# Recurrent stage by position over all 128 images: the rotation folded into weights per position, single steps on VectorE

### What does this kernel compute?

```python
u = inputs @ Wi.T + bi                       # 64 -> 2 * 128
u_c = complex(u[..., :n], u[..., n:])
params = exp(params_log); nu, theta, gamma = params
# the log-step scan computes, for each image and channel,
#   x[t] = exp(-nu + 1j * theta) * x[t - 1] + u_c[t]
y = concatenate([real(x * gamma), imag(x * gamma)], -1)
return y @ Wo.T + bo
```

### What does the change do?

The stage no longer goes by blocks of images. It first normalizes and transposes all eight blocks, and stores the features (f32, twice, on partitions 0 to 63 and 64 to 127) in the order position, image. For each of the 64 positions, ScalarE and VectorE make a table of turned weights: weights times cosine, plus turned weights times sine. TensorE projects the 128 images of a position with that position's weights, so that the projection and the rotation are one matmul. VectorE then makes one recurrence step per position: 256 columns, the real and imaginary parts of 128 images. TensorE projects out with the turned output weights, and adds the residual in the same sum, by half an identity over both copies of the features. Positions go in eight groups of eight; the rings of tables and the two halves of v_in let the engines work on different groups. Rows of H are now in the order position, image, so that the last stage stores its result in two DMAs per block, with 64 contiguous floats (256 bytes) a piece where there were 512 (2 KB). Core of the diff:

```diff
...
+        KG = TILES
+        GROUPS = SEQ // KG
+        T_RING = 4 * KG
+        T = sb("T", [N, T_RING, 2, 2, D])
+        win = sb("win", [P, SEQ, N])
+        h2T = sb("h2T", [P, SEQ, 2, IMAGES // 2])
+        v_in = [sb(f"v_in{i}", [N, KG // 2, 2, IMAGES]) for i in range(2)]
+        ys = [sb(f"ys{i}", [N, KG, 2, IMAGES]) for i in range(2)]
-        decay = sb("decay_c", [N, IMG, SEQ])
...
                 def features_in(b):
                     pe.wait_ge(q["h2_ready"], b + 1)
+                    if b >= 2:
+                        pe.wait_ge(q["h2T_ready"], b - 1)
+                    hold(pe, core.passed)
+                    ps = (ps_T, ps_w)[b % 2]
+                    for t in range(TILES):
+                        for i in range(2):
+                            last = nc.tensor.matmul(ps[i * D:(i + 1) * D, t * P:(t + 1) * P],
+                                                    h2[:, t, :], ident[:], start=True, stop=True)
+                    last.then_inc(q["h2T_ps"], 1)
+                def input_weights(g):
+                    pe.wait_ge(q["table_ready"], KG * (g + 1))
+                    if g > 0:
+                        pe.wait_ge(q["win_ready"], 2 * g)
+                    else:
+                        pe.wait_ge(q["h2T_ready"], NBLK)
+                    hold(pe, core.passed)
+                    for kk in range(KG):
+                        k = g * KG + kk
+                        last = nc.tensor.transpose(ps_w[:, kk * P:(kk + 1) * P],
+                                                   T[:, k % T_RING, 0].rearrange("n p d -> n (p d)"), ident[:])
+                        if kk in (KG // 2 - 1, KG - 1):
+                            last.then_inc(q["table_ps"], 1)
+                def project_in(g, h):
+                    n = 2 * g + h
+                    pe.wait_ge(q["win_ready"], n + 1)
+                    if n > 0:
+                        pe.wait_ge(q["v_in_ready"], KG * n)
+                    for kk in range(KG // 2):
+                        k = g * KG + h * (KG // 2) + kk
+                        for part in range(2):
+                            rows = slice(part * D, (part + 1) * D)
+                            last = nc.tensor.matmul(ps_v[part][:, kk * IMAGES:(kk + 1) * IMAGES], win[rows, k, :],
+                                                    h2T[rows, k].rearrange("p r t -> p (r t)"),
+                                                    start=True, stop=True)
+                    last.then_inc(q["v_in_ps"], 1)
+                def project_out(g, h):
+                    if h == 0 and g >= 2:
+                        pe.wait_ge(q["z3_ready"], g - 1)
+                    for kk in range(h * (KG // 2), (h + 1) * (KG // 2)):
+                        k = g * KG + kk
+                        nc.tensor.matmul(ps_y[g % 2][:, kk, :], h2T[:, k].rearrange("p r t -> p (r t)"),
+                                         half_id[:], start=True, stop=False)
+                        pe.wait_ge(q["ys_ready"], k + 1)
+                        for part in range(2):
+                            last = nc.tensor.matmul(ps_y[g % 2][:, kk, :], ys[g % 2][:, kk, part, :],
+                                                    T[:, k % T_RING, 1, part, :], start=False, stop=part == 1)
+                    if h == 1:
+                        last.then_inc(q["y3_ps"], 1)
+                def result_features(g):
+                    pe.wait_ge(q["h3_ready"], g + 1)
+                    if g > 0:
+                        pe.wait_ge(q["h3_stored"], g)
                     hold(pe, core.passed)
                     for t in range(TILES):
+                        last = nc.tensor.transpose(ps_T[0:D, t * P:(t + 1) * P], H[:, g * TILES + t, :], ident[:])
                     last.then_inc(q["h3T_ps"], 1)
...
+                for b in range(NBLK):
+                    features_in(b)
+                input_weights(0)
+                project_in(0, 0)
+                project_in(0, 1)
+                for g in range(GROUPS + 2):
+                    if g + 1 < GROUPS:
+                        input_weights(g + 1)
+                    if g >= 2:
+                        result_features(g - 2)
+                    if g + 1 < GROUPS:
+                        project_in(g + 1, 0)
+                    if g < GROUPS:
+                        project_out(g, 0)
+                    if g + 1 < GROUPS:
+                        project_in(g + 1, 1)
+                    if g < GROUPS:
+                        project_out(g, 1)
...
+                def features(b):
                     act.wait_ge(q["h2T_ps"], b + 1)
+                    ps = (ps_T, ps_w)[b % 2]
+                    nc.scalar.copy(h2T[:, :, :, b * TILES:(b + 1) * TILES].rearrange("p s r t -> p t r s"),
+                                   ps[:].rearrange("p (t r s) -> p t r s", t=TILES, r=2)
+                                   ).then_inc(q["h2T_ready"], 1)
+                def table_cos(g, lo=0, hi=KG):
+                    if g >= 4 and lo == 0:
+                        act.wait_ge(q["y3_ps"], g - 3)
+                        act.wait_ge(q["table_ps"], 2 * (g - 3))
+                    for kk in range(lo, hi):
+                        k = g * KG + kk
+                        nc.scalar.activation(T[:, k % T_RING].rearrange("n o p d -> n (o p d)"),
+                                             ab[:].rearrange("n o p d -> n (o p d)"), ACT.Copy,
+                                             scale=cos[:, k:k + 1]).then_inc(q["table_cos"], 1)
+                def input_weights(g):
+                    for h in range(2):
+                        act.wait_ge(q["table_ps"], 2 * g + h + 1)
+                        lo = g * KG + h * (KG // 2)
+                        nc.scalar.copy(win[:, lo:lo + KG // 2, :].rearrange("p k n -> p (k n)"),
+                                       ps_w[:, h * HALF:(h + 1) * HALF]).then_inc(q["win_ready"], 1)
+                def inputs(g, h):
+                    act.wait_ge(q["v_in_ps"], 2 * g + h + 1)
+                    if g > 0:
+                        act.wait_ge(q["ys_ready"], (g - 1) * KG + (h + 1) * (KG // 2))
+                    for kk in range(KG // 2):
+                        k = g * KG + h * (KG // 2) + kk
+                        for part in range(2):
+                            nc.scalar.activation(v_in[h][:, kk, part, :], ps_v[part][:, kk * IMAGES:(kk + 1) * IMAGES],
+                                                 ACT.Identity, bias=vb[:, part, k:k + 1]).then_inc(q["v_in_ready"], 1)
...
+                root2(1)
+                features(0)
+                act.wait_ge(q["rec_angle"], 1)
+                nc.scalar.activation(sin[:], red[:], ACT.Sin).then_inc(q["rec_trig"], 1)
+                nc.scalar.activation(cos[:], wrap[:], ACT.Sin).then_inc(q["rec_trig"], 1)
+                for b in range(1, NBLK):
+                    if b + 1 < NBLK:
+                        root2(b + 1)
+                    features(b)
+                    if b == 3:
+                        act.wait_ge(q["rec_trig"], 2)
+                        act.wait_ge(q["rec_prep"], PREP_AB)
+                        table_cos(0)
+                    if b == 5:
+                        table_cos(1)
+                input_weights(0)
+                act.wait_ge(q["rec_prep"], PREP_BIAS)
+                inputs(0, 0)
+                inputs(0, 1)
+                table_cos(2)
+                for g in range(GROUPS + 2):
+                    if g + 1 < GROUPS:
+                        input_weights(g + 1)
+                    if g >= 2:
+                        high(g - 2)
+                    for h in range(2):
+                        if g + 1 < GROUPS:
+                            inputs(g + 1, h)
+                        if g + 3 < GROUPS:
+                            table_cos(g + 3, h * (KG // 2), (h + 1) * (KG // 2))
+                    if 1 <= g <= GROUPS:
+                        root3(g - 1)
...
                 def divide2(s, b):
                     dve.wait_ge(q["root2"], b + 1)
+                    if b > 0:
+                        dve.wait_ge(q["h2T_ps"], b)
+                    norm2[b % 2].divide(nc, s, h2[:]).then_inc(q["h2_ready"], 1)
...
+                def table(k):
+                    dve.wait_ge(q["table_cos"], k + 1)
+                    t = T[:, k % T_RING].rearrange("n o p d -> n (o p d)")
+                    v.scalar_tensor_tensor(t, turned[:].rearrange("n o p d -> n (o p d)"), sin[:, k:k + 1], t,
+                                           ALU.mult, ALU.add).then_inc(q["table_ready"], 1)
+                def step(k):
+                    g, kk = divmod(k, KG)
+                    dve.wait_ge(q["v_in_ready"], 2 * (k + 1))
+                    if kk == 0 and g >= 2:
+                        dve.wait_ge(q["y3_ps"], g - 1)
+                    if k > 0:
+                        dve.wait_ge(q["ys_ready"], k)
+                        before = ys[(k - 1) // KG % 2][:, (k - 1) % KG]
+                    else:
```

(206 more changed lines are left out.)

98 lines of the change are left out of this document (21 added, 77 removed).

### Where does the old version spend its time?

One profiled execution on the slowest core, in us unless ns is written; L12 is line 12 of the kernel. 1 busy time (PEld: TensorE's weight loads), 2 busy tenths in 40 slices (PEclk: granted clock), 3 DMA queues, 4 the chain that ended last, 5 costly groups with the idle time before them and its releaser, 6 DMA issues. The chain is left out here.

```text
span 4954.7 us, 59814 instructions
## 1 busy us (share of the span) xinstructions
PE 4454.1 (90%) x19845; PEld 2178.1 (44%) x19845; DVE 4413.3 (89%) x12275; ACT 4054.5 (82%) x2624; POOL 356.1 (7%) x345
## 2 busy tenths in 40 slices
PE   4559999999999999999999999999999999533698
PEld 2324444444444444444444444444444444233354
DVE  6679999999999999999999999999999998577577
ACT  2249999999999999999999999999999999411011
POOL 0000000000000000000000000000000000112011
PEclk9999999999999999999999999999999999755799
DMA  5256667666766676667666766676667666100465
GB/s 129 75 126 160 156 158 176 154 158 159 172 162 159 155 176 160 159 161 177 158 156 160 175 164 156 157 178 159 157 160 173 157 159 160 33 0 0 150 246 182
DMA packets 229768, 739.54 MB, mean 149 GB/s; under 512 B 25249, under 2 KB 59378, under 8 KB 220114
## 3 DMA queue, kind: packets, MB, share of 16 engines
q1 hardware_dynamic: 205010, 649.20, 49.9%
q0 software_dynamic: 24192, 86.00, 10.5%
q10 hardware_dynamic: 256, 0.52, 0.1%
HBM read 698.92 MB, written 70.26 MB: 155 GB/s over the span
## 5 line engine op out<-in xcount | busy, mean ns | idle before, releaser
L903 PE MATMUL acc<-weight,table 128*128 128x512 f32 x7680 | 3392.6, 596 | 22.4 <-ACT weight L988 22.4
L1032 DVE TENSOR_TENSOR weight<-tile_a,tile_b 128x2048 f32<-128x2048 f32 x960 | 2212.8, 2305 | 132.9 <-DMA tile_a<-sT_all 61.0
L903 PEld LDWEIGHTS acc<-weight,table 128*128 128x128 f32 x7680 | 1436.2, 190 | 1701.1 <-issue 1643.7
L981 ACT ACTIVATE weight<-weight 128x2048 f32<-128x2048 f32 x960 | 1823.4, 1899 | 57.6 <-DVE weight L1032 55.2
L988 ACT ACTIVATE weight<-weight 128x2048 f32<-128x2048 f32 x960 | 1821.3, 1897 | 0.0
L903 PE MATMUL acc<-moved,table 128*128 128x512 f32 x512 | 230.3, 593 | 0.2 <-ACT moved L988 0.2
L1767 DVE SCALAR_TENSOR_TENSOR gated<-ps_h,nb,gateB 128x1024 f32<-128x1024 f32 x128 | 158.5, 1279 | 76.3 <-PE ps_h L1619 66.0
L1045 DVE MATCH_REPLACE8 rest<-listed,sims 128x64 f32<-128x64 f32 x1024 | 207.9, 216 | 0.0
L1049 DVE MATCH_REPLACE8 rest<-listed,rest 128x64 f32<-128x64 f32 x1024 | 202.5, 209 | 0.0
L142 ACT ACTIVATE norm_std<-norm_sumsq,eps 128x8 f32<-128x8 f32 x40 | 11.4, 299 | 233.5 <-DVE norm_sumsq L139 220.3
L1297 PE MATMUL ps_T<-ident,h 128*64 128x128 f32 x64 | 15.1, 418 | 188.6 <-DVE h L147 188.6
(11 more groups left out here) (221 smaller groups left out, 3722.1 us busy)
## 6 DMA issues: line engine op xcount, KB each, us to landing
tile_a<-sT_all SPq DMA_DIRECT2D x512, 512.0 KB, 8.3
tile_b<-sT_all SPq DMA_DIRECT2D x256, 512.0 KB, 8.5
moved<-sT_all SPq DMA_DIRECT2D x128, 512.0 KB, 7.5
moved<-sT_all POOLq DMA_DIRECT2D x128, 512.0 KB, 9.0
gateB<-gates_dram SPq DMA_DIRECT2D x64, 1024.0 KB, 5.7
sT_all<-sT SPq DMA_DIRECT2D x64, 512.0 KB, 5.7
rdenB<-rows_all SPq DMA_DIRECT2D x64, 512.0 KB, 13.1
table_sorted<-in_table SPq DMA_DIRECT2D x16, 1024.0 KB, 11.2
```

Of the source, the lines that this page charges most:

```text
L903: last = mm(acc[u % 2][:, cc], table[:, jp, i, low, :], buffer(u, d)[:, low, cc], start=c == 0, stop=c == CHUNKS - 1)
L981: a.activation(buffer(u, d)[:], buffer(u, d)[:], ACT.Prelu, alpha=STEEP).then_inc(q["bent"], 1)
L1032: v_.tensor_tensor(weight[n % RING][:], spread(tile_a[i % A_RING][:], 1, 2), tile_b[:, 2 * jp:2 * jp + 2], ALU.add).then_inc(q["sum_dve"], 1)
```

### How fast was the old version?

| | |
|---|---|
| median of 3 runs (lowest to highest) | 4961.36 us (4957.34 to 4961.75) |
| the profiled execution: its time, its span | 4956.47 us, 4954.7 us |
| mean granted TensorE clock of the span | 0.963 |
| TensorE (PE) busy | 4454.1 us, 90% |
| VectorE (DVE) busy | 4413.3 us, 89% |
| ScalarE (ACT) busy | 4054.5 us, 82% |
| GpSimd (POOL) busy | 356.1 us, 7% |

### What happened to the run time?

The edit saved 3.2% of the run time.

| | before | after |
|---|---|---|
| median (lowest to highest) | 4959.35 us (4952.86 to 4961.75), 4 runs | 4797.55 us (4793.62 to 4799.85), 4 runs |
| the profiled execution's span | 4954.7 us | 4791.8 us |
| recurrent stage in that execution | 338.8 us | 169.7 us |
| VectorE busy in the stage | 244.0 us | 128.5 us |

The ratio after to before is 0.9675, with an interval of 0.9658 to 0.9692: 162 us faster. It is 169.2 us shorter. The experts behind it take 4.6 us more (336.2 us before, 340.8 after), and the memory stage ended 1.7 us later.

The account below looks back on a forecast made before the run. VectorE was taken to bound the recurrent stage; 57 us of start, 132 of groups and 12 of drain made 201 us, 135 less than before. With 5 us for the store, 4961 - 135 + 5 = 4831 us, range 4785 to 4880.

Parts of the forecast that it names:

- VectorE bounds the stage, and ten rotation operations a block leave it: Recurrent stage: VectorE, busy 227.1 of the last 300.9 us, bounds it; ten 1,024-column operations per block go, dearest 3.4 us.
- 12 us to the first normalized block, 35 us for eight blocks of features, 10 us of hand-offs: Start of the recurrent stage, up to the first recurrence step: 12, 35 and 10 us, 57 us together.
- 16.5 us a group, 132 us in eight groups, with the clock in between: Eight position groups: 16.5 us each, 132 us, TensorE's clock between 1.2 and 2.4 GHz; VectorE needs about 12.5 us per group.
- 12 us of drain: End of the recurrent stage, after the eight groups: 12 us.
- About 5 us more for the output in pieces of 256 bytes: Output store at the kernel's end: 256-byte pieces instead of 2 KB add perhaps 5 us, which no profile row prices.
- The way to slower, with the parts of each half group in a row: Groups: projections, evictions and steps run one after another; stage 381 us, kernel 5011 us; chance of slower 0.03.

### Why the change was faster, and by more than forecast

The main cause: the rotations left VectorE. With both rotations left out of the old kernel, GpSimd's share of them too, and nothing else changed, the recurrent stage fell by 113.0 of the 169.2 us that the change took from it (338.8 to 225.9 us; 169.7 with the change). VectorE's three longest waits stayed as they were (75.0 us with the rotations, 74.1 without). VectorE was then busy 129.7 us, nearly as in the changed kernel (128.5): the recurrence by single steps of 256 columns, with its share of the weight tables, costs VectorE no more than the parts it replaces besides the rotations. The other 56.2 us were, but for 1.2, waits of VectorE. Holding TensorE at 2.4 GHz through most of the stage by extra matmuls, in that old kernel without rotations, brought 23.2 us (202.7). The remaining 33.0 us are what the new kernel is still better by; that this is the order, a group's projections running beside VectorE's work on another group, is read from the trace (VectorE busy 47.3 of 49.0 us in four groups, against 38.9 of 50 in the old order, at clocks of 0.97 and 1.00) and was not tried by itself. A rival stands beside it: the old kernel splits the features into a high and a low part and the new one does not, and VectorE waited 19.3 us for ScalarE's high part in the old kernel without rotations and with the extra matmuls. Nor are the two shares independent: with TensorE's group work made twice, so that it needed 18.4 us a group, the new kernel's stage took 218.2 us, only 7.7 less than the old order without rotations at the lower level. If that run may stand for TensorE at its lower level, most of what the new kernel gains beyond the rotations it gains only at the upper one.

The steps of the prediction, one by one:

- *VectorE bounds the stage, and ten rotation operations a block leave it.* Right, as above. Part of their price was GpSimd's: in the kernel before, operations of the same shape took 3.36 us (ur times cosine) and 1.22 us (yr times cosine), the slow one while GpSimd ran its own product of 3.38 us (start, us, engine, line, operation):

```profile
4465.16 3.38 POOL L1384 TENSOR_TENSOR t<-ur,sin 128x1024 f32<-128x1024 f32 x1 [0.20 <-ACT ui L1351]
4466.26 3.36 DVE L1430 TENSOR_TENSOR vr<-ur,cos 128x1024 f32<-128x1024 f32 x1
...
4483.55 1.22 DVE L1448 TENSOR_TENSOR xr<-yr,cos 128x1024 f32<-128x1024 f32 x1
```

  Summed over the four slowed groups of VectorE operations, 26.9, 12.6, 10.7 and 14.4 us against 9.8, 9.8, 9.8 and 11.0 at the undisturbed mean, that is some 24 us of the 113, an estimate from these rows that no run isolates. The Trainium skill, SBUF — State Buffer, section "Who interferes with whom", says that a VectorE instruction with two SBUF inputs contends with a GpSimd instruction that reads SBUF; the trace agrees (3.36 against 1.22 us).
- *12 us to the first normalized block, 35 us for eight blocks of features, 10 us of hand-offs.* Right in sum, 57 us: the first step came 54.4 us into the stage, counted from the start of the memory stage's last addition into H. Pairs of transposing matmuls did overlap: a block's 16 took 1.97 us at the upper clock and 3.4 to 3.7 us at the lower.
- *16.5 us a group, 132 us in eight groups, with the clock in between.* This is the step that failed in size. From the first step to the end of the last it was 99.5 us, 32.5 less. VectorE's share was priced well (12.5 forecast, 11.8 busy), and TensorE's too (8.75 forecast at 2.4 GHz, 9.8 busy; 17.5 at 1.2 GHz, and 18.4 us with its work twice). The clock's mean over these 99.5 us, 0.86, did lie between the levels, but the group time did not follow a mean: in groups 2 to 5 the clock stood at 1.00 in three of four, and the groups took 12.0 to 12.7 us, VectorE's own time. Only the start was slow: 23.8 us from the first step of group 1 to that of group 2, at 0.70. With extra matmuls ahead of the groups, which held the clock at 1.00 there, it was 16.7 us; 7.1 us were the clock, and 4.4 us of what was left above 12.1 were a wait for ScalarE. The last two groups were cheaper than the others, as they make no tables: 14.9 us from the first step of group 6 to the end of the last step.
- *12 us of drain.* From the end of the last step to the end of the stage it was 15.7 us; in it are two norms, three low parts and a wait of 3.1 us for ScalarE's last high part.
- *About 5 us more for the output in pieces of 256 bytes.* The experts took 4.6 us longer: 335.8 to 337.3 us in four executions with the old store, 339.7 to 342.2 us in three with the new one. At the very end, from the last norm's result to the end of the span, it is 5.5 us instead of 3.8; where the other 3 us lie was not settled.
- *The way to slower, with the parts of each half group in a row.* It did not come about: the projections of the next group run while VectorE makes steps and norm, and from group 2 on no group took more than 12.7 us.

In sum: 201 us were forecast for the stage's path, which took 169.7 us, 31 less: the groups took 32.5 less and the start 2.6 less, the drain 3.7 more. The kernel was forecast at 4831 us and took 4797.55, 33 less; nearly all of that is the groups, sized for a clock in between.

### What carries over to other kernels?

Where a vector engine multiplies by a factor that depends only on position and channel, fold it into the weights of the matmul on either side, and price the fold by the engine that is full: here 113 us of rotations became matmuls on an engine that was busy a third of the stage. When work moves to TensorE, forecast both levels of its clock as two cases, each with its own bound, rather than a mean of them: at one VectorE set the group (12.1 us), at the other TensorE would have (18.4 us with its work twice at the upper level). To test the clock, look at the spacing of the matmuls on the chain, not at the mean granted clock of the stretch.

### What did the runs show of the hardware?

TensorE's granted clock stood at its lower level through stretches of full work. The columns below are stretch, us, busy us (records) of PE, PEld, DVE, ACT and POOL, granted clock, DMA share, GB/s. In the changed kernel, at the groups' start, TensorE was busy throughout the first of these two stretches, at 0.50, and the clock was up in the second:

```profile
4347.40:4361.00 13.60, 13.60 (x71) 13.10 (x70) 8.11 (x19) 7.63 (x24) 0.00 (x0) 0.50 0.00 1
4361.00:4371.40 10.40, 9.28 (x90) 8.56 (x88) 2.90 (x6) 9.13 (x29) 0.00 (x0) 0.96 0.01 2
```

In the run with fillers ahead of the groups TensorE worked at 1.00, waited for 2.2 us, and then had a granted clock of 0.55 over 14 us of full work:

```profile
4377.50:4388.20 10.70, 9.78 (x96) 9.06 (x96) 10.53 (x23) 8.84 (x27) 0.00 (x0) 1.00 0.01 2
4388.20:4390.40 2.20, 0.06 (x2) 0.05 (x2) 2.13 (x4) 1.40 (x4) 0.00 (x0) 1.00 0.00 0
4390.40:4404.40 14.00, 14.00 (x84) 13.24 (x84) 10.88 (x23) 8.70 (x26) 0.00 (x0) 0.55 0.00 1
```

A ScalarE copy of 128 x 1,024 elements out of PSUM took 1.92 us where it wrote elements 512 bytes apart (the features in the order position, image), and 1.10 us in the kernel before where it wrote them in a row (ur and ui, with a bias). The row of the slow one in the kernel after, and one of the others in the kernel before:

```profile
L1334 ACT COPY h2T<-ps_T 128x1024 f32<-128x1024 f32 x4 | 7.7, 1918 | 6.5 <-PE ps_T L1246 6.5
```

```profile
L1351 ACT ACTIVATE ur<-ps_u,bi 128x1024 f32<-128x1024 f32 x8 | 8.8, 1097 | 5.0 <-PE ps_u L1307 5.0
```

The kind of operation does not explain it: in the kernel after, two copies of 128 x 512 elements out of PSUM, written in a row, took 1.10 us together (the evictions of the turned weights). No run changed the stride alone.

The Trainium skill, SBUF — State Buffer, section "Door 1: The DMA port swizzle", says that SBUF has lines of 16 bytes and that an access that crosses to a new one pays a penalty; the 1.92 us against 1.10 fit that.
